# Unread products of constants on TensorE in front of two of its waits

## The edit

A helper `spin(n)` issues n matmuls of two constants, `tri` (128x128, f16) and `cum_t` (128x256, f16), into the first 256 columns of bank `YB`. Nothing reads them. Ten stand at the end of `k0`, and so in front of `turn`; ten stand at the beginning of `y0`, and so behind `turn`, after the wait for `s_ol`, which moves ahead of the wait for `s_xin`.

```diff
+            def spin(n):
+
+                for _ in range(n):
+                    mm(YB[:, 0:W], m["tri"], m["cum_t"], start=True, stop=True, skip_group_check=True)
+
             def turn(b, p):
                 pe.wait_ge(s_u, 2 * b + 2)
                 wait(pe, s_sz, 2 * b)
@@ pair(j), k @@
                     for i in range(2):
                         mm(G[i][:, W:384], bt[i][:, P:W], ct[i][:, P:W], start=True, stop=True,
                            skip_group_check=True).then_inc(s_sc, 1)
+                    if j == 0:
+                        spin(10)
                 return k
 
             def pair_y(j):
                 def y(b, p):
                     if j == 0:
+                        wait(pe, s_ol, 2 * b)
+                        spin(10)
                         pe.wait_ge(s_xin, b + 1)
-                    if j == 0:
-                        wait(pe, s_ol, 2 * b)
                     elif j == 2:
                         pe.wait_ge(s_yd, 2 * b + 1)
                     for i in range(2):
```

## The program it belongs to

```python
def reference(x, scharr, w_in, w_out, dt_bias, D, shared_w1, shared_w2, experts_w1, experts_w2, gate_w):
    h = edges(grey(x), scharr)                      # 16 x 256 x 256
    h = h + mixer(layernorm(h), w_in, w_out, dt_bias, D)
    h = h + experts(layernorm(h), shared_w1, shared_w2, experts_w1, experts_w2, gate_w)
    return h

# mixer, for each image: proj = u @ w_in.T, split into z, x, B, C, dt, A, trap, angles;
# per head (8 heads) a scan over 256 steps, then
#   y = scan + D * x ;  out = (y * silu(z)) @ w_out.T
# experts: one shared and the two best of 8, each silu(x @ w1.T) @ w2.T
```

## Baseline

| | |
|---|---|
| median of 3 runs | 1288.55 us (1283.28 to 1289.45) |
| the profiled execution: its own time | 1285.63 us |
| its span in the trace | 1283.6 us |
| mean granted clock of TensorE over the span | 0.952 |
| busy: TensorE, VectorE, ScalarE, GpSimd | 90%, 62%, 54%, 38% |
| chain that ended last | TensorE 45%, VectorE 2%, ScalarE 1% |
| mixer, 100 to 640 us: TensorE, VectorE busy | 476.10 us, 453.13 us of 540.00 us |

### One profiled run, no edit

The page is one execution under the profiler, slowest core; times in us unless marked ns, Lnnn a source line. Parts: engine busy times, 40 slices in busy tenths (PEclk is TensorE's granted clock), DMA queues, the critical chain, the costliest instruction groups (busy, mean ns, idle before and its releaser), DMA issues. The chain is left out here.

```text
span 1283.6 us, 29043 instructions
## 1 busy us (share of the span) xinstructions
PE 1154.4 (90%) x9822; PEld 990.2 (77%) x9823; DVE 795.6 (62%) x1515; ACT 695.8 (54%) x1288; POOL 492.4 (38%) x531
## 2 busy tenths in 40 slices
PE   1688988898988899889767999999999999999998
PEld 1476777677777677777656999899989999999997
DVE  6578889888888888888737664333333333433332
ACT  2556655666655666666426765544444444444443
POOL 0223434333434433343302775144444444444421
PEclk9889889998888999899769999999999999999999
DMA  4111022222022222112122552122222222223325
GB/s 170 42 59 43 34 74 76 75 74 66 13 68 74 74 74 74 37 38 65 51 99 74 198 197 85 51 43 47 46 48 48 47 49 49 49 49 49 57 42 164
DMA packets 61987, 88.97 MB, mean 69 GB/s; under 512 B 8882, under 2 KB 52578, under 8 KB 61874
## 3 DMA queue, kind: packets, MB, share of 16 engines
q1 hardware_dynamic: 44290, 65.64, 15.6%
q0 software_dynamic: 17072, 20.61, 9.8%
q10 hardware_dynamic: 576, 2.09, 0.4%
HBM read 56.41 MB, written 26.88 MB: 65 GB/s over the span
## 5 line engine op out<-in xcount | busy, mean ns | idle before, releaser
L323 PE MATMUL bank<-scratch,ffn_lo 128*128 128x256 f16 x1008 | 276.2, 274 | 0.0
L1369 ACT ACTIVATE scratch<-bank 128x512 f32<-128x512 f32 x220 | 130.9, 595 | 261.4 <-PE bank L323 245.6
L1415 DVE SCALAR_TENSOR_TENSOR scratch<-scratch 128x512 f16<-128x512 f32 x220 | 152.5, 696 | 172.3 <-ACT scratch L1374 172.3
L321 PE MATMUL bank<-scratch,ffn_hi 128*128 128x256 f16 x880 | 241.2, 274 | 7.0 <-DVE scratch L1408 7.0
L321 PE MATMUL bank<-ffn_hi,scratch 128*128 (+1 forms) x880 | 239.9, 273 | 3.5 <-DVE scratch L1423 3.5
L322 PE MATMUL bank<-scratch,ffn_hi 128*128 128x256 f16 x880 | 241.1, 274 | 0.0
L322 PE MATMUL bank<-ffn_lo,scratch 128*128 (+1 forms) x880 | 239.9, 273 | 0.0
L323 PE MATMUL bank<-ffn_hi,scratch 128*128 (+1 forms) x880 | 239.9, 273 | 0.0
L1336 POOL DMA_INDIRECT h_sum<-scratch x78 | 125.7, 1611 | 206.8 <-DVE scratch L1430 194.9
L321 PE MATMUL bank<-scratch 128*128 128x256 f16 (+3 forms) x512 | 149.8, 304 | 27.4 <-PEq L178 24.1
L322 PE MATMUL bank<-scratch 128*128 128x256 f16 (+3 forms) x512 | 150.6, 303 | 0.0
(11 more groups left out here) (216 smaller groups left out, 2513.4 us busy)
## 6 DMA issues: line engine op xcount, KB each, us to landing
scratch<-in_x SPq DMA_DIRECT2D x16, 768.0 KB, 5.9
scratch<-in_w_ffn SPq DMA_DIRECT2D x16, 640.0 KB
ffn_lo<-in_w_ffn SPq DMA_DIRECT2D x16, 512.0 KB, 5.0
h_sum<-ffn_lo SPq DMA_DIRECT2D x16, 256.0 KB, 4.3
x_rows<-ffn_lo SPq DMA_DIRECT2D x16, 256.0 KB, 4.4
scratch<-x_rows SPq DMA_DIRECT2D x16, 256.0 KB
scratch<-h_sum SPq DMA_DIRECT2D x16, 256.0 KB, 3.0
ffn_hi<-scratch SPq DMA_DIRECT2D x8, 448.0 KB, 6.2
```

Source lines behind the costliest of these rows:

```text
L321: pe.matmul(out, a[0], b[0], start=start, stop=False, skip_group_check=True)
L323: return pe.matmul(out, a[1], b[0], start=False, stop=stop, skip_group_check=True)
L1369: A(hs[n % 2], H[n][:, :], ACT.Silu, scale=inv1).then_inc(s_silu, 1)
L1415: STT(hT[r][1][:, c, :], hs[n % 2].rearrange("p (c t) -> p c t", c=2), S_FH, hT[r][0][:, c, :], ALU.mult, ALU.subtract).then_inc(s_hl, 1)
```

## Timing with the edit

The kernel now needs 0.52% less time.

The kernel became faster by about 7 us: 1281.86 us in the median (1279.22 to 1286.79), against 1289.09 us for the kernel before in the same series (1282.07 to 1296.87). The ratio is 0.9948, with a 95% interval of 0.9932 to 0.9965. The profiled execution took 1279.91 us.

A forecast was written before the change was run, and what follows sets the result against it. The prediction took TensorE, slowed by clock drops, to bound the mixer stage: 1.4 us an image, about 22 us over 16 images, less 4 us for short waits and remaining drops. 1288.6 - 18 = about 1270 us, between 1258 and 1284.

The forecast's parts named there:

- The products fit into the waits: Mixer stage, TensorE: ten added products take about 1.1 us and fit inside each wait, 1.43 us and 1.33 us per image.
- TensorE waits only in these two places: Mixer stage: per image TensorE waits twice, before the transposes of u (1.43 us) and the first product of y (1.33 us).
- The clock comes back: Mixer stage: after both waits the clock falls to 0.50 for 5 to 9 us in most images; the products can restore it.
- The period that is left at full clock: Mixer stage: an image at full clock takes 36.4 us, not 37.8; 1.4 us less, about 22 us over 16 images.
- VectorE takes none of it away: Mixer stage: VectorE, busy nearly as long as TensorE, ends both waits but takes nothing off the gain of 1.4 us an image.

## Looking back

### Why the prediction was right in direction and wrong in size

The forecast was 1270 us, 18 us less than before; measured were 1281.86 against 1289.09 us, 7 us less.

**The products fit into the waits: right.** Ten of them took 1.25 to 1.27 us; between 60 and 640 us the wait for u fell from 22.2 us in all to 3.7 us, and in one image that ahead of the first y from 1.33 to 0.24 us. They hardly held up the path: in 14 of 16 images the transposes of u began within 0.1 us of the end of its normalisation, in the other two 0.38 and 0.78 us behind it. Nor does TensorE lack the time for them: with VectorE shortened, TensorE did its work and the 20 products in 36.0 us an image, while the changed kernel takes 37.2. That TensorE waits only in these two places was not quite so: it also waited for the gated output, 13.5 us in 15 images.

**The clock comes back: right for the greater part.** Between 100 and 600 us TensorE lost 34 us of full rate before and 12 us after, so 22 us of rate were regained. With VectorE shortened too, the granted clock between 100 and 500 us was 1.00.

**The period that is left at full clock: wrong, and this is the step that failed.** The forecast read it from one image, 36.4 us, and took 37.8 - 36.4 = 1.4 us for each of 16 images, with nothing taken away by VectorE. The changed kernel, with most of the clock kept, takes 37.2 us an image; the term was 0.6 us and not 1.4. That image lies near the start of the stage, and the marks for its ends were instructions of GpSimd: the very next period by the same mark is 39.7 us (138.46 to 178.12 us). From its own transposes of u to the next on TensorE the same image took 36.95 us (101.74 to 138.69 us). And it showed the limit already, in the kernel before: at a clock of 1.00 TensorE waited there for the masked scores of the third pair.

```profile
116.48 0.41 PE L969 MATMUL bank<-ffn_hi,ffn_lo 128*128 128x64 f32 x2 [1.73 <-DVE ffn_lo L803]
```

The clock itself was worth about what the forecast took for it: with VectorE shortened, the products brought the period from 37.6 to 36.0 us, 1.6 us an image.

**VectorE takes none of it away: wrong, and the reason for the miss.** The forecast knew that VectorE is busy nearly as long as TensorE (453 of 540 us), but the time in which it is idle is not room: most of it is waits that stand inside its own loop. In one image of the changed kernel 4.56 us of 37.36 are waits for GpSimd and ScalarE, 2.17 of them for three steps of ScalarE that began when VectorE's own step ahead of them had ended, and no wait for TensorE is among them; in images with a drop of the clock VectorE still waited 0.2 to 0.8 us for scores. VectorE's loop, 37.36 us in that image, is the floor that TensorE reached.

**The main cause of the measured outcome.** The kernel before ran on TensorE with its clock drops, in 37.8 us an image, and VectorE's loop stood only 0.6 us behind it. The added products lifted TensorE off; the time then fell to VectorE's floor and no further, and TensorE spent the rest of its regained rate waiting for the masked scores of the third pair (1.80 us in an image; before, at most 0.42 us in the images between 150 and 600 us). The chip runs show it from both sides. With 1.0 us an image taken off VectorE, the changed kernel fell to 1262.0 us, 36.0 us an image. With the same taken off VectorE in the kernel before, the time stayed: 1286.0 against 1286.75 us, ratio 1.0005 (0.9985 to 1.0026). The same 20 products are worth 7 us over the full VectorE and 24 us over the shortened one. Twelve more products in the wait ahead of the third pair left the period at 37.2 us, though 4 us more of full rate came back.

The Trainium skill, page "TensorE: Matmul & The Clock Gate", section "HAM oscillation — how this bites in real kernels", reckons the extra time of a throttled kernel as the time at half clock times one half. An estimate by that page for this change is the 22 us of rate regained between 100 and 600 us; the measured 7 us disagree, as TensorE stopped being the engine that sets the time. The page "Perfetto Trace Analysis" of the Trainium skill, section "Optimization Strategies", advises to work on the engines that the matmul engine waits for; the run with VectorE shortened agrees: with the products it took 1262.0 us, ratio 0.9828 (0.9801 to 0.9854), where the products alone gave 0.9948.

What stays open: how the 7 us divide between the two groups of ten (the first ten alone gave a ratio of 0.9963, 0.9936 to 0.9990, and a period of 37.4 us), why 1.0 us off VectorE brought 1.2 us an image, and why the clock falls in some images of the changed kernel and not in others. Taking ScalarE's logarithm, whose table load is 1.28 us of the wait of 2.17 us, out of VectorE's loop by another order of pieces was not tried.

### What to carry to other kernels

Filler products that keep TensorE's clock up cost next to nothing here, as they lay inside waits, but they brought only the distance to the next engine's loop: 7 us for 22 us of rate. To find that distance beforehand, take one period on the other engine and sort its idle time by who ended it, and then ask what that engine had waited for itself. In the changed kernel ScalarE had waited for VectorE before it released it (27.1 us in 13 images): that wait belongs to VectorE's loop and is no slack. With VectorE shortened in the kernel before, the same wait grew from 26.2 to 31.0 us, and in the image looked at ScalarE had waited 2.01 us for TensorE first: there it only passed TensorE's delay on. The waits for scores that TensorE itself ended, 8.2 us in 460 us before, fell to 2.9 us. A floor is read from many periods and from the engine that sets it, not from the shortest period of a mark on a third engine.

### What was not expected of the hardware

The same wait does not always cost the clock. In the changed kernel the third pair's y waits 1.80 us at 340.22 us and the clock of that image is 0.95; in a later image the clock is 1.00 throughout, and its row reads:

```profile
452.32 0.43 PE L974 MATMUL bank<-ffn_hi,ffn_lo 128*128 128x64 f32 x2 [1.80 <-DVE ffn_lo L803]
```

So the length of a single wait did not tell whether the clock fell behind it.
